# Joined diagonal tiles, and V products in pairs, in a causal attention kernel on eight cores

### What does this kernel compute?

```python
xn = layernorm(x)                                   # x: (4, 4096, 1024)
q  = rms_norm((xn @ Wq) by 16 heads of 64)          # the first 32 of 64 are used in the scores
kv = xn @ Wkv                                       # 128 latent columns
k  = rms_norm((kv @ Wk) by 16 heads of 32)
v  = (kv @ Wv) by 16 heads of 32
probs = softmax(causal(q[..., :32] @ k.T / 8))
attn  = (probs @ v, padded to 64 per head) @ Wo
ffn   = quantised(xn) @ quantised(weight).T + bias  # blocks of 32, FP6 grid
out   = x + attn + ffn
```

### What was edited?

The diagonal of a quad becomes five steps: tile 8g alone, three steps that each join tile 8g + i (its 512 - 64i columns) with tile 8g + 8 - i (64i columns, put into the columns that the first leaves free in the same banks and buffer), and tile 8g + 4 alone in the upper 256 columns. A joined step has two sets of score products, one exponential of full width, one mask of two triangles, two sets of V products and two additions on VectorE. The stage has 272 steps in place of 320. TensorE's order in an even step is scores, then products of FFN and output projection up to the goal of the next step; in an odd step scores, then V products of steps s - 2 and s - 1, then denominators where they are due. The copy of a quad's rows out of its bank, the denominators and the reciprocals move to fit: the copy behind the second addition of the next quad, denominators in the first odd step from its third on, reciprocals two to a step. Semaphore counts go by steps or sets in place of single products, and ScalarE waits for the scores last.

```diff
@@ -209,18 +209,32 @@
         RBANK = (3, 4, 7)
 
 
-        steps = [(g, qd, kt) for g in range(4) for qd in range(4) for kt in range(8 * g + 8)]
+
+
+        def parts_of(g):
+            full = [[(kt, 0, 0, 512)] for kt in range(8 * g + 1)]
+            pairs = [[(8 * g + i, 64 * i, 64 * i, 512 - 64 * i), (8 * g + 8 - i, 0, 512 - 64 * i, 64 * i)]
+                     for i in range(1, 4)]
+            return full + pairs + [[(8 * g + 4, 256, 256, 256)]]
+
+        steps = [(g, qd, parts) for g in range(4) for qd in range(4) for parts in parts_of(g)]
         NS = len(steps)
-        first_col = lambda g, kt: 64 * max(0, kt - 8 * g)
-        diag_before = np.cumsum([0] + [int(kt >= 8 * g) for g, _, kt in steps]).tolist()
+        is_diag = lambda s: steps[s][2][0][0] >= 8 * steps[s][0]
+        quad_no = lambda s: 4 * steps[s][0] + steps[s][1]
+
+        low = lambda s: 256 if len(steps[s][2]) == 1 and steps[s][2][0][3] == 256 else 0
+        diag_before = np.cumsum([0] + [int(is_diag(s)) for s in range(NS)]).tolist()
+        adds_before = np.cumsum([0] + [len(st[2]) for st in steps]).tolist()
         chunk_of, chunks = [], []
-        for s, (g, qd, kt) in enumerate(steps):
+        for s, (g, qd, parts) in enumerate(steps):
+            kt = parts[0][0]
             if kt % 8 == 0:
                 chunks.append((qd, kt // 8, s))
             chunk_of.append(len(chunks) - 1)
-        quad_first = [s for s, (g, qd, kt) in enumerate(steps) if kt == 0]
-        quad_last = [s for s, (g, qd, kt) in enumerate(steps) if kt == 8 * g + 7]
-        quad_no = lambda s: 4 * steps[s][0] + steps[s][1]
+        quad_first = [s for s in range(NS) if s == 0 or quad_no(s) != quad_no(s - 1)]
+        quad_last = [s - 1 for s in quad_first[1:]] + [NS - 1]
+
+        den_at = [next(s for s in range(quad_first[q] + 2, NS) if s % 2 == 1) for q in range(1, 16)]
 
         row_tiles = [12, 13, 0, 1, 2, 3, 4, 5, 6, 7, 14, 15, 8, 9, 10, 11]
         units = [(rt, hf, rt >= 12) for rt in row_tiles for hf in range(2)]
@@ -230,15 +244,17 @@
         goal = [32, 32 + 72, 32 + 72 + 120, FILL]
         fill_to = []
         for g in range(4):
-            ws = [512 - first_col(g, kt) for gg_, _, kt in steps if gg_ == g]
+            ws = [sum(p[3] for p in st[2]) for st in steps if st[0] == g]
             base = goal[g - 1] if g else 0
             acc_w = np.cumsum(ws) / sum(ws)
             fill_to += [int(base + round(a * (goal[g] - base))) for a in acc_w]
 
         for g in range(1, 4):
             cap = unit_start[2 * row_tiles.index(4 * (g - 1))] + 8
-            for s in range(quad_first[4 * g], quad_first[4 * g] + 8):
+            for s in range(quad_first[4 * g], den_at[4 * g - 1] + 4):
                 fill_to[s] = min(fill_to[s], cap)
+
+        fill_to = [fill_to[min(s + 1, NS - 1)] if s % 2 == 0 else fill_to[s] for s in range(NS)]
         unit_at = [next(s for s in range(NS) if fill_to[s] >= unit_start[u + 1]) for u in range(32)]
         tile_at = [next(s for s in range(NS) if fill_to[s] > unit_start[2 * i]) for i in range(16)]
         finals = [(rt, hf) for rt in range(12, 16) for hf in range(2)]
...
@@ -388,12 +404,14 @@
             e.wait_ge(ld_fb, 16)
             add_bias(0)
             add_bias(1)
-            for s, (g, qd, kt) in enumerate(steps):
-                if kt >= 8 * g:
-                    c0 = first_col(g, kt)
+            for s, (g, qd, parts) in enumerate(steps):
+                if is_diag(s):
+
                     e.wait_ge(a_e, s + 1)
-                    pm = ap(o_p + 2048 * (s % 3) + c0, [[512, 4], [1, 64]])
-                    e.tensor_tensor(pm, pm, ap(o_cst + 128, [[0, 4], [1, 64]]), OP.mult).then_inc(g_m, 1)
+                    blocks = [[parts[0][1], len(parts)], [1, 64]]
+                    pm = ap(o_p + 2048 * (s % 3) + parts[-1][1], [[512, 4]] + blocks)
+                    mask = ap(o_cst + 128, [[0, 4], [0, len(parts)], [1, 64]])
+                    e.tensor_tensor(pm, pm, mask, OP.mult).then_inc(g_m, 1)
                 for i in range(2, 16):
                     if tile_at[i] == s:
                         add_bias(i)
@@ -473,26 +491,28 @@
 
 
             def probs_v(s):
-                g, qd, kt = steps[s]
-                c0 = first_col(g, kt)
+                g, qd, parts = steps[s]
                 qn_ = quad_no(s)
-                if kt == 0 and qn_ >= 2:
+                if s == quad_first[qn_] and qn_ >= 2:
                     e.wait_ge(v_rec, 4 * (qn_ - 1))
-                if kt >= 8 * g:
+                if is_diag(s):
                     e.wait_ge(g_m, diag_before[s + 1])
-                for h in range(4):
-                    off = o_ring + 2048 * (chunk_of[s] % 3) + 1024 + 128 * (kt % 8) + 32 * h
-                    mm(bank(4 + qn_ % 2, c0, 512 - c0, 32 * h, 32), tl(off, 32),
-                       tl(o_p + 2048 * (s % 3) + 512 * h + c0, 512 - c0),
-                       kt == 0, kt == 8 * g + 7, tp=(0, 32 * h), skipg=True).then_inc(p_av, 1)
+                for kt, pc, oc, w in parts:
+                    for h in range(4):
+                        off = o_ring + 2048 * (chunk_of[s] % 3) + 1024 + 128 * (kt % 8) + 32 * h
+                        m = mm(bank(4 + qn_ % 2, oc, w, 32 * h, 32), tl(off, 32),
+                               tl(o_p + 2048 * (s % 3) + 512 * h + pc, w),
+                               kt == 0, s == quad_last[qn_], tp=(0, 32 * h), skipg=True)
+                    m.then_inc(p_av, 1)
 
             def denominators(qn_):
                 e.wait_ge(v_cp, qn_ + 1)
-                e.wait_ge(v_acc, quad_last[qn_] + 1)
+                e.wait_ge(v_acc, adds_before[quad_last[qn_] + 1])
                 acc = o_acc1 if qn_ % 2 else o_acc0
                 for h in range(4):
-                    mm(bank(4 + qn_ % 2, 0, 512, 32 * h, 32), ones32, tl(acc + 512 * h, 512),
-                       True, True, tp=(0, 32 * h), skipg=True).then_inc(p_den, 1)
+                    m = mm(bank(4 + qn_ % 2, 0, 512, 32 * h, 32), ones32, tl(acc + 512 * h, 512),
+                           True, True, tp=(0, 32 * h), skipg=True)
+                m.then_inc(p_den, 1)
 
             def out_mm(rt, hf, qd, b, start, stop):
                 at = tl(o_at + 2048 * (rt // 4 % 2) + 512 * qd + 128 * (rt % 4), 128)
@@ -522,24 +542,28 @@
 
             e.wait_ge(a_t, n_r)
             filled = 0
-            for s, (g, qd, kt) in enumerate(steps):
-                c0 = first_col(g, kt)
+            for s, (g, qd, parts) in enumerate(steps):
                 n = chunk_of[s]
-                if kt % 8 == 0:
+                if parts[0][0] % 8 == 0:
                     e.wait_ge(ld_kv[n % 3], 32 * (n // 3 + 1))
                 e.wait_ge(a_e, s)
-                for h in range(4):
-                    mm(bank(h, c0, 512 - c0),
-                       tl(o_ring + 2048 * (n % 3) + 128 * (kt % 8), 128, 32 * h, 32),
-                       tl(o_q + 2048 * qd + 512 * g + c0, 512 - c0, 32 * h, 32),
-                       True, True, tp=(32 * h, 0)).then_inc(p_s, 1)
-                if s:
+                for kt, pc, oc, w in parts:
+                    for h in range(4):
+                        m = mm(bank(h, pc, w),
+                               tl(o_ring + 2048 * (n % 3) + 128 * (kt % 8), 128, 32 * h, 32),
+                               tl(o_q + 2048 * qd + 512 * g + oc, w, 32 * h, 32),
+                               True, True, tp=(32 * h, 0), skipg=True)
+                m.then_inc(p_s, 1)
+                if s % 2 == 1:
+                    if s >= 3:
+                        probs_v(s - 2)
                     probs_v(s - 1)
-                if kt == 2 and s > 2:
-                    denominators(quad_no(s) - 1)
-                for f in range(filled, fill_to[s]):
-                    fill(f)
-                filled = fill_to[s]
+                    if s in den_at:
+                        denominators(den_at.index(s))
+                else:
+                    for f in range(filled, fill_to[s]):
+                        fill(f)
+                    filled = fill_to[s]
             e.wait_ge(a_e, NS)
             probs_v(NS - 1)
             denominators(15)
...
@@ -681,28 +705,38 @@
             e.wait_ge(st_v[1], 16 * 32)
             e.wait_ge(st_k[0], 16 * 8)
             e.wait_ge(st_k[1], 16 * 8)
+            def copy_rows(qn_):
+                e.wait_ge(p_av, adds_before[quad_last[qn_] + 1])
+                e.wait_ge(v_at, qn_)
+                e.tensor_copy(tl(o_av, 512), bank(4 + qn_ % 2)).then_inc(v_cp, 1)
+
             k_out = 0
-            for s, (g, qd, kt) in enumerate(steps):
-                c0, w = first_col(g, kt), 512 - first_col(g, kt)
+            for s, (g, qd, parts) in enumerate(steps):
                 qn_ = quad_no(s)
                 o_acc = o_acc1 if qn_ % 2 else o_acc0
-                acc = ap(o_acc + c0, [[512, 4], [1, w]])
-                pr = ap(o_p + 2048 * (s % 3) + c0, [[512, 4], [1, w]])
-                if kt >= 8 * g:
```

(56 more changed lines are left out.)

### What did one profiled run look like?

How to read it: one execution, slowest core, us unless ns; L and a number is a source line. 1 busy time by engine, 2 the same in 40 slices (tenths; PEclk the granted TensorE clock), 3 DMA queues, 4 the chain that set the end, 5 groups by cost and what they waited for, 6 DMA issues and landing times.

```text
span 1588.6 us, 21161 instructions; the slowest of 8 cores (1565.8 to 1588.6 us)
## 1 busy us (share of the span) xinstructions
PE 1453.5 (91%) x7216; PEld 507.6 (32%) x7216; DVE 1093.6 (69%) x1093; ACT 657.2 (41%) x605; POOL 200.9 (13%) x244
## 2 busy tenths in 40 slices
PE   5899899999997998998999999999999998998988
PEld 2444444444442332222222222222222222222223
DVE  2787877878784567667676767676776766767662
ACT  1133333333232334444545454544455555555540
POOL 0011111111112221112011101010201102001010
PEclk8999888889887889999999999999999999999998
DMA  9253643545336223222222231331321313131101
GB/s 304 61 172 91 182 146 86 166 145 173 93 91 214 55 53 77 70 60 61 60 60 60 67 76 45 68 86 38 82 70 38 80 40 80 34 84 37 39 9 53
DMA packets 38456, 139.35 MB, mean 88 GB/s; under 512 B 4944, under 2 KB 5072, under 8 KB 36176
## 3 DMA queue, kind: packets, MB, share of 16 engines
q1 hardware_dynamic: 30672, 112.83, 25.9%
q0 software_dynamic: 7680, 25.17, 5.0%
HBM read 104.43 MB, written 33.55 MB: 87 GB/s over the span
## 4 chain that ended last, share of the span: by engine, by line
PE 67%; ACT 18%; DVE 6%; issue 5%; POOL 1%; DMA 1%; SPq 1%; ACTq 1%; DVEq 0%; POOLq 0%
PE psB L404 38%; PE psA L404 27%; ACT arena L804 17%; PE psB L441 1%; POOL arena L396 1%; DMA arena<-x 1%; PE psA L441 1%; DVE arena L566 1%; DVE arena L604 1%; DVE arena L595 1%; DVE arena L606 1%; DVE arena L602 1%; DVE arena L587 1%; SPq L277 0%; DVE arena L623 0%
## 5 line engine op out<-in xcount | busy, mean ns | idle before, releaser
L404 PE MATMUL psB<-arena 128*32 128x512 f32 (+8 forms) x4000 | 974.5, 575 | 18.4 <-POOL arena L396 11.7
L701 DVE TENSOR_TENSOR arena<-arena 128x2048 f32<-128x2048 f32 (+7 forms) x304 | 603.9, 1986 | 321.1 <-ACT arena L804 191.0
L804 ACT ACTIVATE arena<-psA 128x2048 f32<-128x2048 f32 (+3 forms) x320 | 506.3, 1582 | 540.5 <-PE psA L404 501.2
L404 PE MATMUL psA<-arena 32*128 32x512 f32 (+9 forms) x2832 | 466.2, 583 | 81.5 <-ACT arena L804 65.0
L404 PEld LDWEIGHTS psB<-arena 128*32 128x32 f32 (+1 forms) x4000 | 294.5, 138 | 641.1 <-issue 638.4
L404 PEld LDWEIGHTS psA<-arena 32*128 32x128 f32 (+1 forms) x2832 | 164.8, 190 | 379.3 <-issue 379.3
L396 POOL TENSOR_TENSOR arena<-arena 128x256 f32<-128x256 f32 x128 | 101.2, 790 | 909.0 <-ACT arena L804 908.9
L367 POOL DMA_DIRECT2D v_d<-arena x64 | 40.1, 631 | 258.1 <-ACT arena L784 258.1
L623 DVE TENSOR_REDUCE arena<-arena 128x16 f32<-128x512 f32 x32 | 21.9, 685 | 66.8 <-ACT arena L765 66.8
L772 ACT ACTIVATE arena<-arena 128x25 f32<-128x25 f32 x34 | 7.6, 224 | 144.4 <-DVE arena L637 121.5
L668 DVE RECIPROCAL arena<-psB 128x128 f32<-128x128 f32 x64 | 60.6, 950 | 2.4 <-PE psB L404 2.4
(11 more groups left out here) (47 smaller groups left out, 431.8 us busy)
## 6 DMA issues: line engine op xcount, KB each, us to landing
arena<-x SPq DMA_DIRECT2D x48, 512.0 KB, 6.6
arena<-khat_d SPq DMA_DIRECT2D x40, 512.0 KB, 5.8
arena<-v_d SPq DMA_DIRECT2D x40, 512.0 KB, 7.1
arena<-xt SPq DMA_DIRECT2D x16, 1024.0 KB, 10.7
v_d<-arena POOLq DMA_DIRECT2D x64, 128.0 KB, 3.3
khat_d<-arena POOLq DMA_DIRECT2D x16, 512.0 KB, 3.4
xd_d<-arena POOLq DMA_DIRECT2D x16, 512.0 KB, 8.3
arena<-xd_d SPq DMA_DIRECT2D x16, 512.0 KB, 5.6
```

The costliest lines, as they stand in the source:

```text
L404: return e.matmul(out, lhsT, rhs, start=start, stop=stop, tile_position=tp, skip_group_check=skipg)
L701: e.tensor_tensor(acc, acc, pr, OP.add).then_inc(v_acc, 1)
L804: e.activation(ap(o_p + 2048 * (s % 3) + c0, [[512, 4], [1, w]]), bank3(0, [[512, 4], [1, w]], c0), AF.Exp).then_inc(a_e, 1)
```

### How long did it take before?

| | |
|---|---|
| time, median of 3 runs | 1579.58 us (1578.91 to 1599.92) |
| profiled execution | 1590.18 us; span of the slowest core 1588.6 us |
| TensorE matmul busy | 1453.5 us, 91% |
| VectorE busy | 1093.6 us, 69% |
| ScalarE busy | 657.2 us, 41% |
| GpSimd busy | 200.9 us, 13% |
| attention stage, 640 to 1588 us | TensorE 871.4 of 948 us busy, granted clock 0.99 |
| exponentials (L804) | 320, 506.3 us in all |
| chain that ended last | TensorE 67%, ScalarE 18%, VectorE 6%, issue 5% |

### What did the forecast say?

Attention was taken as bound by TensorE and ScalarE taking turns on one set of four score banks, with TensorE the limit in two-product steps. Sum: 1579.6 - 48 - 11 - 5 = 1516 us; predicted 1517, range 1497 to 1542.

### Faster or slower?

The edit saved 5.0% of the run time.

The kernel after takes 1505.65 us (median of 4 runs, 1499.61 to 1510.98) against 1579.24 us; the ratio is 0.9503, 95% interval 0.9413 to 0.9593. The profiled execution took 1501.05 us; the span of its slowest core is 1499.5 us.

What follows compares the result with a forecast made beforehand.

Steps and rivals of the forecast that it cites:

- The alternating order gives about 11 us in groups two to four: Attention's full steps: pairs alternating one and two products fall from 7.46 to 7.1-7.4 us, saving about 9 plus 2 us.
- this price: TensorE in attention: V products of one step cost 1.19 us, two sets in a row about 2.05 us.
- A round that waits for ScalarE stays at 3.45 to 3.48 us: Attention steps with one FFN or output product: an odd step was to stay at 3.48 us.
- Joined tiles save 3 us in each of 16 quads, 48 us: Diagonal of each quad: 19.63 us falls to 16.6 by fewer round trips, 48 us in 16 quads.
- The 0.2 us put down for a second set of scores: Three joined pairs of a diagonal: a second set of scores was to cost about 0.2 us each.
- VectorE, GpSimd and the ring of three have slack: Attention: VectorE, GpSimd and the ring of three were claimed to have slack; no size was given.
- The first group gives 17 us (12 by joined tiles, 5 by alternation): First group of queries, all diagonal and rich in FFN or output products: alternation was to give some 5 us more.
- The strongest way to the other side: Each quad's diagonal: late VectorE adds and held-back V products stall the exponential some 3.5 us, leaving 1575 us.

### Why was the prediction right in its outcome, and which of its steps failed?

The forecast was 1517 us, within 1497 to 1542; measured are 1505.65 us. The frame was right: in attention TensorE and ScalarE go round on one set of score banks, and the change shortens these rounds and makes them fewer. The sizes were not, and one cause was not seen. That the sum came out near is partly luck, as its errors cancel.

**The largest single cause of the gain is the alternating order of TensorE.** Taken out alone it costs 31.3 of the 78.4 us that the last three groups of queries gain (898.3 against 867.0 us). The two changes to ScalarE's wake-up (how soon it starts once the scores are there) cost 17.3 and 11.1 us taken out one at a time, 28.4 together if they add, and the joined tiles 24.7. No one of the three makes most of the gain, and they overlap: the sum is 84.4 us. The alternating order was not tried by itself in the kernel before.

What each kernel takes in the last three groups, in us; the diagonals are those of the twelve quads, the full steps the rest:

| kernel | in all | diagonals | full steps |
|---|---|---|---|
| before | 945.4 | 246.6 | 698.8 |
| before, ScalarE's wait for the scores moved last | 928.5 | 243.3 | 685.2 |
| after | 867.0 | 193.1 | 673.9 |
| after, that wait put first again | 884.3 | 198.5 | 685.8 |
| after, four increments of the scores' semaphore a step | 878.1 | 197.0 | 681.1 |
| after, diagonal tiles single | 891.7 | 223.2 | 668.5 |
| after, TensorE's order not alternating | 898.3 | 214.0 | 684.3 |
| the same, FFN and output products ahead of the V products | 880.8 | 198.8 | 682.0 |

- **The alternating order gives about 11 us in groups two to four: under-sized, as the diagonal was left out.** Taken out, it cost 31.3. For full steps the forecast was near: without alternation they took 10.4 us more. The other 20.9 us lie in the diagonals, where the term counted nothing. Two things are at work. V products of a joined step that come right behind the scores wait for GpSimd's mask and hold back the next scores, though ScalarE is free; in the alternating order they come later. TensorE's waits for the mask are 9.4 us in the kernel before, 14.7 with joined tiles and no alternation, and none after. With the FFN and output products put ahead of the V products these waits are 1.1 us, and 17.5 of the 31.3 us are gone. The remaining 13.8 us need the pairing. Two sets of V products in a row take 1.93 us, one set with output products behind it 1.26; as two FFN or output products by themselves take 1.99 in place of 1.72, a pair of steps has 0.32 us less work for TensorE. Its busy time over the last three groups falls from 856 to 814 us. The forecast had this price right (0.33 us less per pair of steps, which is 42 us over the 126 pairs of these groups) and used it only where TensorE set the step.
- **A round that waits for ScalarE stays at 3.45 to 3.48 us: failed, by a cause that was in the diff and was not read.** ScalarE's wait for the scores moved behind its two other waits, which are met earlier. Moving it alone, in the kernel before, cut a round from 3.45 to 3.34 us and the last three groups by 16.9 us, with TensorE's busy time unchanged; moving it back in the kernel after cost 17.3. The other part is that the scores' semaphore is raised once in a step, by the last product: with four increments again a round took 3.34 in place of 3.28 us, and the last three groups 11.1 us more. The time from the start of the scores to the start of the exponential is 1.43 us before, 1.32 with the wait moved alone, 1.26 after. The Trainium skill, "Perfetto Trace Analysis", section "Identifying Dependency Chains", says that an instruction with waits on several engines may get further wait instructions inserted ahead of it. The runs would fit a price for what still has to be gone through once the late semaphore comes; their traces don't show such instructions themselves, so the reason for the 0.11 us is not shown, only its size.
- **Joined tiles save 3 us in each of 16 quads, 48 us: right mechanism, over-sized.** For the twelve quads of the last three groups that is 36 us; undoing the join alone cost 24.7. The diagonals took 30.1 us more single than joined, 2.5 in a quad (18.40 against 15.72 us in one of the last group); rounds of 3.28 us make each round saved cheaper. The 0.2 us put down for a second set of scores did not come, as two sets take 1.15 to 1.20 us and one 1.14. The full steps gave 5.4 us back (673.9 us with joined tiles, 668.5 without), in part for the next reason.
- **"VectorE, GpSimd and the ring of three have slack": failed in three of the twelve quads.** In a joined step VectorE adds twice, behind a mask of two triangles. So it can be late with the copy that frees the bank for the denominators. TensorE waited 0.64, 1.29 and 0.70 us for it, and these rounds took 4.63, 5.29 and 4.69 us where the third round of a quad took 3.98 to 4.01 before. Part of the lateness is contention: an addition of 128x768 took 2.87 us beside GpSimd's bias addition (3.61 us), 0.96 us without it. The Trainium skill, "Advanced Engine Details and Errata", section "GPSIMD Details", has GpSimd and VectorE share a read and a write interface; these durations agree with it.
- **The first group gives 17 us (12 by joined tiles, 5 by alternation): over-sized.** On core 0 it went from 87.7 to 80.8 us, 6.9 less, at granted clocks of 0.98 and 0.96. Rounds that wait for VectorE stand in it: in the longest, 8.13 us, TensorE stands 3.25 us for the copy. How much of the shortfall is theirs and how much the clock's stays open.
- **Behind the last exponential** the kernel takes 46.1 us where it took 43.1, which the forecast did not count: TensorE now waits 4.28 us for the copy behind the additions of the joined tiles, ahead of the last denominators, where it waited 1.20.
- **The strongest way to the other side** was a stall of ScalarE on a free probability buffer of some 3.5 us per diagonal. It did not come: on core 0, ScalarE's idle time put down to VectorE's additions is 14.7 us in eight places in all of attention, and it was 12.1 in five before.

On core 0 the sum closes: 78.4 us in the last three groups and 6.9 in the first, 1.0 ahead of attention, less 3.0 behind its end, are the 83.3 us between its spans of 1577.3 and 1494.0 us (the medians of the slowest core differ by 73.6). The forecast had 64: 47 in the last three groups and 17 in the first. In the last three groups 28 us of ScalarE's wake-up and 20 of the alternation were missing, 11 of the joined tiles were too much, and 6 us are counted in more than one part. In the first group and behind the end another 13 were too much.

### What carries over to other kernels?

When two engines take turns on one buffer, write the wait that comes last behind those that are met early, and let only the last producer raise the semaphore: here 0.17 us a round, and 28 us in all if the two parts add, for two small edits. Put work that hangs on a third engine (here the V products behind GpSimd's mask) where it cannot hold back what feeds the other side of the round, and group small matmuls of one kind. Then check what the busy time saved has become: pairing the V products took 42 us of work off TensorE, and 28 of them were idle time again, as the round that waits for ScalarE had become the limit.

### What was not expected of the hardware?

- The order of three waits ahead of one ScalarE instruction, with two of them met earlier, changed the time from the scores' start to the exponential's by 0.11 us (1.43 to 1.32 in the kernel before, 1.37 to 1.26 in the kernel after).
- Four increments of a semaphore, by matmuls that run side by side, in place of one: 0.06 us later start of the waiting engine (rounds of 3.34 in place of 3.28 us).
- Matmuls of four heads in column groups of the array take 1.07 us for one set of 512 columns by itself (the denominators, x8), 1.93 us for two sets in a row, and still 1.93 us for the four sets of two joined steps (32 records in place of 16), which have the same 1024 columns in all. A narrow second set cost nothing of its own there.
